# Reordering the landmark loop's instructions and moving the Fourier mixing matmuls from its last steps to its first

## The diff under test

1. The mixing matmuls move from steps 11 to 13 to steps -5 to -2, one 256-column block at a time, into PSUM banks 4 to 7 (the logits' banks, whose first use then waits for `wf_done`). Three ScalarE copies become two.
2. VectorE scales the tokens (`ln_scale`) ahead of adding the value bias, so it no longer stands behind the V projection; it scales its half of kernel_2 of b-1 right after the column maximum instead of one step later; and it takes the reciprocal row sums ahead of the first logits' maxima.
3. TensorE transposes the scaled tokens ahead of the column sums instead of behind them; the first logits come behind the landmark logits.
4. ScalarE copies k out of PSUM ahead of the transposed tokens (yT) instead of behind them.

```diff
 # ScalarE
                         exponentials(b, 1)
+                        if has(c):
+                            act.wait_ge(k_ps, c + 1)
+                            copy_qk(act, 0, q32[c % 2], parts[c % 2], k_done, (1,))
                         if has(b + 5):
                             act.wait_ge(yT_ps, b + 6)
                             act.activation(yT[:].rearrange("p k m -> p (k m)"), bank(0), ACT.Copy).then_inc(yT_done, 1)
-                        if has(c):
-                            act.wait_ge(k_ps, c + 1)
-                            copy_qk(act, 0, q32[c % 2], parts[c % 2], k_done, (1,))
-                        if b in (TAIL, TAIL + 1):
-                            a = b - TAIL
-                            act.wait_ge(pr_ps, a + 1)
-                            act.activation(prT[:, a].rearrange("p k n -> p (k n)"), bank(0), ACT.Copy).then_inc(pr_ready, 1)
-                        if b == TAIL + 2:
+                        if b == -3:
+                            act.wait_ge(pr_ps, 1)
+                            act.activation(prT, bank(4, 4).rearrange("p (a k) n -> p a k n", a=2)[:, :, :, 0:D],
+                                           ACT.Copy).then_inc(pr_ready, 1)
+                        if b == -2:
                             act.wait_ge(wf_ps, 1)
-                            act.activation(wf[:].rearrange("p k n -> p (k n)"), bank(0), ACT.Copy, scale=1.0 / D).then_inc(wf_done, 1)
+                            act.activation(wf[:], bank(4, 2)[:, :, 0:D], ACT.Copy, scale=1.0 / D).then_inc(wf_done, 1)
 # VectorE
-                        for c in normalized(b):
-                            if c < b - 1:
-                                normalize(dve, c, HALF, H).then_inc(k2_dve, 1)
+                        if has(b + 5):
+                            if has(b + 4):
+                                dve.wait_ge(yT_ps, b + 5)
+                            ln_scale(dve, b + 5, b + 5, ln_rstd_done, y_done)
                         if has(b + 4):
                             dve.wait_ge(v_ps, b + 5)
 ...
-                        if has(b + 5):
-                            if has(b + 4):
-                                dve.wait_ge(yT_ps, b + 5)
-                            ln_scale(dve, b + 5, b + 5, ln_rstd_done, y_done)
                         if has(b - 1):
                             dve.wait_ge(col_ps, b)
                             dve.tensor_reduce(cmax[:, b - 1:b], bank(3), axis=AX.X, op=ALU.max).then_inc(col_done, 1)
-                        for c in normalized(b):
-                            if c == b - 1:
-                                normalize(dve, c, HALF, H).then_inc(k2_dve, 1)
+                            normalize(dve, b - 1, HALF, H).then_inc(k2_dve, 1)
                         if has(b + 3):
 ...
+                        if has(b):
+                            dve.wait_ge(exp_done, 2 * b + 2)
+                            if has(b - 2):
+                                dve.wait_ge(k2_pool, (b - 1) * CHUNK)
+                                dve.wait_ge(k2_dve, b - 1)
+                            dve.reciprocal(rinv[:, b % 2], rsum[:]).then_inc(rinv_done, 1)
                         if TAIL <= b < NB:
                             for n in range((b - TAIL) * 2, (b - TAIL) * 2 + 2):
 ...
-                        if has(b):
-                            dve.wait_ge(exp_done, 2 * b + 2)
-                            ...
-                            dve.reciprocal(rinv[:, b % 2], rsum[:]).then_inc(rinv_done, 1)
 # TensorE
                     def logits(c, f):
                         if has(c):
                             if f == 0:
                                 pe.wait_ge(lm_loaded[c % 2], (c // 2 + 1) * (2 * LOADS))
+                            if c == 0:
+                                pe.wait_ge(wf_done, 1)
 ...
+                    MIXING = {-5: ((0, 0),), -4: ((0, 1), (1, 0)), -3: ((1, 1),)}
+
+                    def mixing_weights(a, o):
+
+                        if (a, o) == (0, 0):
                             pe.wait_ge(in_fft, 32)
-                            pe.wait_ge(yT_done, NB)
-                        else:
-                            pe.wait_ge(pr_ready, a)
+                        cols = slice(o * P, o * P + P)
+                        for k in range(NK):
+                            pe.matmul(bank(4 + 2 * a + o)[:, 0:D], wri[:, a, k, cols], cs[:, 0, k, :],
+                                      start=k == 0, stop=False)
+                            last = pe.matmul(bank(4 + 2 * a + o)[:, 0:D], wri[:, 1 - a, k, cols],
+                                             cs[:, 1 + a, k, :], start=False, stop=k == NK - 1)
+                        if (a, o) == (1, 1):
+                            last.then_inc(pr_ps, 1)
 ...
                             project_tokens(pe, 3, wv[0]).then_inc(v_ps, 1)
+                        if has(b + 5):
+                            pe.wait_ge(y_done, (b + 6) * NT)
+                            if has(c):
+                                pe.wait_ge(yT_done, c + 1)
+                            transpose_y(pe, yT_ps)
                         if has(b - 1):
                             pe.wait_ge(rinv_done, b)
 ...                        (column sums of b-1)
-                        if has(b + 5):
-                            pe.wait_ge(y_done, (b + 6) * NT)
-                            if has(c):
-                                pe.wait_ge(yT_done, c + 1)
-                            transpose_y(pe, yT_ps)
+                        logits(b + 1, 0)
+                        logits(b + 1, 1)
+                        if b in MIXING:
+                            for a, o in MIXING[b]:
+                                mixing_weights(a, o)
+                        if b == -2:
+                            pe.wait_ge(pr_ready, 1)
+                            mixed_weights()
                         if TAIL <= b < NB:
                             for n in range((b - TAIL) * 2, (b - TAIL) * 2 + 2):
                                 first_logits(n)
-                        logits(b + 1, 0)
-                        logits(b + 1, 1)
-                        if b in (TAIL - 1, TAIL):
-                            mixing_weights(b - TAIL + 1)
-                        if b == TAIL + 1:
-                            mixed_weights()
                         if b == NB - 1:
-                            pe.wait_ge(wf_done, 1)
                             maxima_to_rows(pe, 0, 0)
```

More of the change, by code:

```diff
@@ L728, in _ @@
                                                   axis=AX.X, op=ALU.max, negate=True).then_inc(first_done, 1)
-                        if has(b):
-                            dve.wait_ge(exp_done, 2 * b + 2)
-                            if has(b - 2):
-                                dve.wait_ge(k2_pool, (b - 1) * CHUNK)
-                                dve.wait_ge(k2_dve, b - 1)
-                            dve.reciprocal(rinv[:, b % 2], rsum[:]).then_inc(rinv_done, 1)
                         if b == NB - 1:
@@ L763, in logits, with mixed_weights @@
                             last.then_inc(s_ps, 1)
-                    def mixing_weights(a):
-                        if a == 0:
+                    MIXING = {-5: ((0, 0),), -4: ((0, 1), (1, 0)), -3: ((1, 1),)}
+                    def mixing_weights(a, o):
+                        if (a, o) == (0, 0):
                             pe.wait_ge(in_fft, 32)
-                            pe.wait_ge(yT_done, NB)
-                        else:
-                            pe.wait_ge(pr_ready, a)
+                        cols = slice(o * P, o * P + P)
[6 more added lines that the diff above has]
+                            last.then_inc(pr_ps, 1)
+                    def mixed_weights():
                         for o in range(NK):
@@ L774, in mixing_weights @@
                             for k in range(NK):
-                                pe.matmul(bank(0)[:, o * D:(o + 1) * D], wri[:, a, k, cols], cs[:, 0, k, :],
+                                pe.matmul(bank(4 + o)[:, 0:D], prT[:, 0, k, cols], cs[:, 0, k, :],
                                           start=k == 0, stop=False)
[L777 to L789, removed]
+                                last = pe.matmul(bank(4 + o)[:, 0:D], prT[:, 1, k, cols], cs[:, 2, k, :],
                                                  start=False, stop=k == NK - 1)
```

## What the kernel has to compute

```python
def _L0_attn_ref(x, Wq, bq, Wk, bk, Wv, bv):
    ...
    Q_lm = Q.reshape(b, h, NUM_LANDMARKS, seg, d).mean(axis=-2)
    K_lm = K.reshape(b, h, NUM_LANDMARKS, seg, d).mean(axis=-2)
    kernel_1 = jax.nn.softmax(jnp.einsum('bhld,bhmd->bhlm', Q, K_lm), axis=-1)
    kernel_2 = jax.nn.softmax(jnp.einsum('bhmd,bhnd->bhmn', Q_lm, K_lm), axis=-1)
    kernel_3 = jax.nn.softmax(jnp.einsum('bhmd,bhld->bhml', Q_lm, K), axis=-1)
    X = jnp.matmul(jnp.matmul(kernel_1, _iterative_inv(kernel_2)), jnp.matmul(kernel_3, V))
    ...

def _L1_ffn_ref(x, w_freq_real, w_freq_imag, bias):
    w = jax.lax.complex(w_freq_real, w_freq_imag)
    x_freq = jnp.fft.fft(x, axis=-1)
    y_freq = jnp.einsum('bnd,do->bno', x_freq, w)
    y = jnp.real(jnp.fft.ifft(y_freq, axis=-1))
    return y + bias

h = _L0_tok_ref(x, ...)
h = h + _L0_attn_ref(_layernorm(h, axis=-1), ...)
h = h + _L0_ffn_ref(_layernorm(h, axis=-1), L0_ffn_weight)
h = h + _L1_attn_ref(_layernorm(h, axis=-1), ...)
h = h + _L1_ffn_ref(_layernorm(h, axis=-1), ...)
```

## The kernel as it stood

| | us |
|---|---|
| median of three runs | 1846.54 |
| lowest, highest | 1842.0, 1848.52 |
| the profiled execution: its own time | 1842.0 |
| its span in the profile | 1840.2 |
| TensorE matmul busy, whole span | 1635.8 (89%) |
| VectorE busy | 1256.8 (68%) |
| ScalarE busy | 1089.5 (59%) |
| GpSimd busy | 524.3 (28%) |

### Profiler output for the unedited kernel

How to read it: one execution, slowest core, us unless ns; L and a number is a source line. 1 busy time by engine, 2 the same in 40 slices (tenths; PEclk the granted TensorE clock), 3 DMA queues, 4 the chain that set the end, 5 groups by cost and what they waited for, 6 DMA issues and landing times. The chain is left out here.

```text
span 1840.2 us, 41543 instructions
## 1 busy us (share of the span) xinstructions
PE 1635.8 (89%) x15606; PEld 1456.7 (79%) x15606; DVE 1256.8 (68%) x3683; ACT 1089.5 (59%) x2728; POOL 524.3 (28%) x1048
## 2 busy tenths in 40 slices
PE   6767766999999999999999999999957988988986
PEld 6656655999999999999999999999846777777764
DVE  4468865776677677667757766776655877877864
ACT  2478864756766675676667576666713544544543
POOL 1468851223222222322222222323210111111110
PEclk9888987999999999999999999999977999999999
DMA  5579876123303312330331233030023343343340
GB/s 155 140 209 256 242 224 185 35 61 93 82 14 93 94 35 61 93 88 8 92 94 29 67 92 71 26 76 3 1 69 121 104 141 111 117 151 118 122 138 19
DMA packets 100543, 180.96 MB, mean 98 GB/s; under 512 B 16109, under 2 KB 78829, under 8 KB 92493
## 3 DMA queue, kind: packets, MB, share of 16 engines
q1 hardware_dynamic: 99910, 176.73, 34.3%
q10 hardware_dynamic: 432, 1.57, 0.2%
HBM read 111.01 MB, written 78.25 MB: 103 GB/s over the span
## 5 line engine op out<-in xcount | busy, mean ns | idle before, releaser
L965 POOL TENSOR_TENSOR ya<-ey,e 128x32 f32<-128x32 f32 x768 | 284.8, 382 | 751.8 <-ACT e L1002 747.0
L1222 PE MATMUL ps<-ey 128*128 128x144 f32 x3072 | 414.9, 288 | 3.0 <-DVE ey L1096 2.7
L1222 PEld LDWEIGHTS ps<-ey 128*128 128x128 f32 x3072 | 387.4, 190 | 13.7 <-DVE ey L1096 13.0
L1002 ACT ACTIVATE e<-ps 128x288 f32<-128x288 f32 x768 | 296.9, 419 | 143.1 <-PE ps L1222 110.0
L1246 PE MATMUL ps<-gu,e 128*128 128x144 f32 x2560 | 346.5, 289 | 0.4 <-DVE gu L1084 0.4
L1246 PEld LDWEIGHTS ps<-gu,e 128*128 128x128 f32 x2560 | 322.6, 190 | 10.0 <-issue 9.3
L1015 ACT ACTIVATE ey<-ps 128x288 f32<-128x288 f32 x640 | 248.7, 411 | 99.2 <-PE ps L1246 69.2
L1084 DVE SCALAR_TENSOR_TENSOR gu<-ey,e 128x256 f32<-128x256 f32 x640 | 270.0, 422 | 0.0
L1096 DVE SCALAR_TENSOR_TENSOR ey<-ey,ya 128x32 f32<-128x32 f32 x640 | 115.2, 189 | 190.2 <-ACT ey L1015 172.3
L1081 DVE SCALAR_TENSOR_TENSOR gu<-e,ey 128x32 f32<-128x32 f32 x768 | 158.9, 211 | 81.0 <-ACT e L1002 76.7
L1533 PE MATMUL ps<-mask,identb 128*128 128x256 bf16 x512 | 144.8, 283 | 41.3 <-DVE nmax L1438 15.1
(11 more groups left out here) (182 smaller groups left out, 2972.3 us busy)
## 6 DMA issues: line engine op xcount, KB each, us to landing
k_scratch<-expo SPq DMA_DIRECT2D x16, 1024.0 KB, 4.7
k2n<-k_scratch SPq DMA_DIRECT2D x16, 1024.0 KB, 11.4
qstk<-tok_parts SPq DMA_DIRECT2D x16, 768.0 KB, 5.4
kstk<-tok_parts SPq DMA_DIRECT2D x16, 768.0 KB, 8.2
tok_parts<-partsb SPq DMA_DIRECT2D x32, 384.0 KB, 2.6
tok_parts<-partsb SPq DMA_DIRECT2D x32, 256.0 KB, 2.9
tok_parts<-tok_parts SPq DMA_DIRECT2D x28, 256.0 KB, 6.9
tok_parts<-partsa SPq DMA_DIRECT2D x18, 384.0 KB, 2.9
```

The lines of the kernel that those rows point to most:

```text
L965: pool.tensor_tensor(ya[:, a], ey[:, a, :, P:EW], e2[:, a, :, P:EW], ALU.add).then_inc(ya_done, 1)
L1002: act.activation(e2[:, a], prod(a)[:, :, 0:EW], ACT.Copy).then_inc(sq_act, 1)
L1222: last = pe.matmul(prod(a)[:, i, 0:EW], ey[:, a, i, 0:P], ey[:, a, i, :], start=True, stop=True)
```

## A guess before measuring

No engine is saturated in the steady part; handovers cost time, and DMA share 0.90 and GpSimd's 89% cap the gain at about 10%. Steady 6 plus tail 9 minus start 2 saves 13 us: 1833 us, range 1820 to 1843.

## On the chip

The kernel now needs 1.3% more time.

The changed kernel is slower: median 1872.58 us of four runs (1867.57 to 1878.34) against 1847.04 us, a ratio of 1.0134 with a 95% interval of 1.0103 to 1.0165. Its profiled span is 1863.2 us against 1840.2. The landmark loop holds almost all of the difference: the first load of kernel_2 behind it is issued at 315.9 us, before at 294.9 us, 21 of the 23 us.

What follows compares the result with a forecast made beforehand.

Steps and rivals of the forecast that it cites:

- Scaling ahead of the V projection removes the transposes' wait, 0.5 us a step, 6 us in all.: Landmark loop's steady part: TensorE's 8.1 us wait for scaled tokens goes; 0.5 us over some 12 steps, 6 us.
- GpSimd busy at 89% and the DMA engines at 0.90 cap the gain.: Landmark loop's steady part: these busy shares limit the gain to at most about 10%, 1.2 us a step.
- Taking the mixing out of the tail gives 9 us.: Landmark loop's tail: removing three mixing blocks of about 4 us ahead of the column sums saves some 9 us.
- The mixing costs 2 us at the start.: Loop's start: about 9 us of moved TensorE work falls in gaps beside a filling DMA pipeline; 2 us charged.
- The strongest way to the other side: Loop: late yT copy delays q, mixing delays first logits; steady part loses 16 us, time 1854; slower given 0.05.

## Review

### Why the prediction was wrong

The main cause, outright: the change closed two chains through engines that follow their instructions in order. Moving the mixing matmuls alone made the kernel 4.8 us faster (1842.8 us). The new orders around them cost about 30 us (1872.6 less 1842.8 us), and roughly half of that lies in each chain:

- The last four steps, in which the first logits now stand behind the landmark logits and the reciprocal ahead of the first logits' maxima: with these two orders put back the kernel took 1855.7 us instead of 1872.6, 16.9 us less. With the steady orders put back instead (1854.4 us, only the copy of the transposed tokens left late) 11.6 us were left to the 1842.8. So the tail's part is 12 to 17 us.
- The steady steps have the rest, 13 to 18 us. Putting back the token scaling and the transposes gave 11.0 us by itself, and putting VectorE's scaling of kernel_2 back to one step later, on top of it, another 7.2 us.

The single gains add up to more than the 30 us (16.9, 11.0 and 7.2 make 35.1), as each was measured with the other chains in a different state. The traces, one of each kernel, say the same: between the column sums of sequences 0 and 11 the changed kernel took 142.0 us against 127.5 us with the mixing alone moved, and between those of 11 and 15 it took 49.9 against 36.8 us.

The steps of the prediction, one by one:

- **Scaling ahead of the V projection removes the transposes' wait, 0.5 us a step, 6 us in all.** This step failed, and with the wrong sign. The wait was read as TensorE's loss (8.1 us in 120), and the question of what else the two swapped instructions release was not asked. The value bias add frees the PSUM bank for the column sums, and these free VectorE's column maximum. With y ahead of it VectorE waited about 0.9 us for GpSimd's rstd and then about 2 us for the column sums in every step, on the chain that sets the step: 7.5 and 18.4 us in 120. The old order had 3.7 us for the column sums and 8.9 us for the V projection. TensorE's wait for y rose to 37.1 us. Behind that wait the column sums ran at the lower clock, 1.73 us instead of 1.08 in the step shown, and VectorE stood for them; with scaling and transposes put back they took 1.08 us again.
- **GpSimd busy at 89% and the DMA engines at 0.90 cap the gain.** The cap was no forecast. Both shares fell (GpSimd busy 90.6 of 120 us, DMA 0.76), because the step was a chain of handovers, and busy shares do not say which way a reordering moves that.
- **VectorE's scaling of kernel_2 right behind the column maximum**, instead of one step later, was left out of the sum. It now begins with GpSimd's half, at the same release, and VectorE's subtraction that makes the third bf16 part of q and k follows it. These four instructions from 217.48 to 221.74 us took 4.26 us. Where they run alone in these kernels, VectorE's scaling takes 1.21, its third-part subtraction 1.23 and GpSimd's two together 2.04 us, 4.48 in sum: they gained next to nothing by running side by side. The third-part subtraction took 2.06 us for 1.58 before and GpSimd's scaling 1.85 for 1.33. With this scaling put back, on top of the token scaling and the transposes, the kernel took 1854.4 us instead of 1861.6. The Trainium skill, "SBUF — State Buffer", section "Who interferes with whom", says that a VectorE instruction with two SBUF inputs and a GpSimd instruction that reads SBUF contend for a port that one of them holds for its whole instruction; the 4.26 us agree with that. Such longer instructions are about half of the longer step. By the busy shares VectorE works 10.7 us of a step of 13.7 us and idles 3.0; before it worked 9.7 us of 11.8 and idled 2.1 (an estimate from 94.0 and 99.0 us busy in 120).
- **Taking the mixing out of the tail gives 9 us.** The mechanism was right: mixing does stand right ahead of the column sums, in blocks of 3.7, 4.6 and 5.6 us. Moving the mixing alone gave 4.8 us in the kernel's time, where this term less the 2 us charged at the start stood for 7. The stretch that had held the three blocks (column sums of sequence 10 to those of 15) was 10.9 us shorter in the trace, no less than the 9 us; but the ten steps ahead of it were 4.9 us longer, with no order changed. What made them longer stays open, so how much too large the 9 us were is not shown.
- **The first logits behind the landmark logits**, and the reciprocal ahead of their maxima, were not priced at all: 12 to 17 us, one of the two largest terms. The trace before showed the price of it, since two rounds of TensorE and VectorE (from 280.8 to 286.7 us) ran beside exponentials from 280.0 to 285.7 us. Behind the exponentials the rounds add to them, and the step without mixing went from 8.0 to 12.5 us.
- **The mixing costs 2 us at the start.** No such cost is seen: with the mixing alone moved, sequence 0's column sums begin at 117.7 us, before at 117.3, and kernels that are the same up to there differ by 1.1 us.
- **The strongest way to the other side** was the copy of the transposed tokens behind the k copy, with 16 us. Put back alone it gave 4.0 us with overlapping intervals (1868.6 us), so it was not the chain in the changed kernel. It is a second limit close behind: once the scaling and transposes were put back, putting this back too gave another 5.6 us.

The forecast of 1833 us therefore had one term of the right sign (mixing out of the tail) and missed the two chains that decide. The span behind the loop was 2 us longer than before; the eight traces differ by 8 us there, so nothing is read from it.

### What to carry to other kernels

Where no engine is saturated and all run in order, price a reordering by walking the closed chain of one step (maxima to maxima, say) and naming for each moved instruction who waits for what it releases: a shared buffer's release, such as a PSUM bank, counts as much as data. Work that alternates between two engines belongs beside a long instruction run of a third, not behind it. Take each part of a mixed change as a candidate of its own: here one part gained 4.8 us and the rest lost 30.

### What the runs showed of the hardware

Beside GpSimd's scaling, VectorE's scaling and third part on SBUF float operands were nearly serial with it (4.26 us elapsed against 4.48 us summed from lone instructions). I had counted the two engines as independent. The loop's last 50 us of the changed kernel ran at a mean granted clock of 0.50, TensorE's lower level of 1.2 GHz, with TensorE busy 21.6 of 49.9 us; the column sums' 32 matmuls took 1.94 us there, and 1.08 us where the clock was full. A mean hides where the lower level falls: from 130 to 250 us it was 0.86 in the changed kernel and 0.87 before, yet in the changed kernel the column sums behind TensorE's wait for y ran at 0.69 to 0.50 (215 to 217 us), on the chain that set the step. By the lengths of the column sums this was some 6 us over sequences 1 to 9 (16.1 us against nine times 1.08), an estimate.
